# Down projection: where the row sums and the weights are made, how many buffers they have, and where x is added

### What is the reference?

```python
xn = layernorm(x)                                   # x: (4, 2048, 2048) f32
# attention block on xn: layernorm, QKV, RoPE, softmax, output projection, + xn
# feed-forward block on xn, weights are integers 0..255, ZERO_POINT = 128
g = xn @ ((gate_w - 128) * gate_scale[:, None]).T   # 8192 columns
u = xn @ ((up_w - 128) * up_scale[:, None]).T
h = silu(g) * u
ffn = h @ ((down_w - 128) * down_scale[:, None]).T  # 2048 columns
out = x + (attn(xn) + xn) + ffn
```

### Which lines change?

Five things change together. All row sums of the down stage are made by VectorE, none by GpSimd. Weights that are one block minus 128 are made by ScalarE; VectorE keeps the differences of two blocks. `wd` and `hd` have three buffers in place of two. The order of the products in the first group is swapped, and with it the engine that takes each bank; the last outputs of a half are scaled and added to sooner (the last eight partly before the last products, with `tail` tiles for the rest). And x with its normalised form is added in the output projection: pieces of x are loaded into three `xr` tiles, ScalarE scales them, and VectorE adds them to the product before the store to `accs`, so that the down stage loads `accs` alone.

```diff
-GROUPS = [[(0, (2, 3), (1024, 1536, "-")), (4, (3,), (0, 1024, "+"))],
+GROUPS = [[(0, (3,), (0, 1024, "+")), (4, (2, 3), (1024, 1536, "-"))],
...
-        self.wd = [[at(f"wd{i}{j}", [128, 1024], BF16, 87808 + 4096 * i + 2048 * j) for j in range(2)] for i in range(2)]
+        self.wd = [[at(f"wd{i}{j}", [128, 1024], BF16, o + 2048 * j) for j in range(2)]
+                   for i, o in enumerate((87808, 91904, 102144))]
         self.hd = [[at(f"hd{i}{j}", [128, 2, 512], BF16, o) for j, o in enumerate(os)]
-                   for i, os in enumerate(((96000, 98048), (100096, 157440)))]
-        self.xl = [at(f"xl{i}", [128, 512], F32, 102144 + 2048 * i) for i in range(3)]
-        self.accl = [at(f"accl{i}", [128, 512], F32, 108288 + 2048 * i) for i in range(3)]
-        self.dsc = [at(f"dsc{i}", [128, 512], F32, o) for i, o in enumerate((114432, 159488))]
+                   for i, os in enumerate(((96000, 98048), (100096, 157440), (106240, 108288)))]
+        self.xl = [at(f"xl{i}", [128, 512], F32, 110336 + 2048 * i) for i in range(3)]
+        self.dsc = [at(f"dsc{i}", [128, 512], F32, o) for i, o in enumerate((227072, 159488))]
+        self.tail = [at(f"tail{i}", [128, 512], F32, o) for i, o in enumerate((89856, 98048))]
...
+            e.wait_ge(self.s_wd, BY_DVE[before])
+            e.wait_ge(self.s_wa, BY_ACT[before])
...
-            e.wait_ge(self.s_wd, i + 1)
-            e.wait_ge(self.s_hv, COUNT["v"][i])
-            if COUNT["p"][i]:
-                e.wait_ge(self.s_hp, COUNT["p"][i])
+            e.wait_ge(self.s_wa, BY_ACT[i])
+            e.wait_ge(self.s_wd, BY_DVE[i])
+            e.wait_ge(self.s_hv, SUMS[i])
...
-    def sum_rows(self, e, i, engine):
-        k = i % 16
-        for j, by in MADE[i]:
-            if by != engine:
-                continue
-            if i < 2:
-                e.wait_ge(self.s_m, 7 * (NJ - 1))
-            else:
-                self.left(e, i - 2)
-            if i < 16 and k == 8:
-                e.wait_ge(self.s_h, 64)
-            if i < 16 and k > 8:
-                e.wait_ge(self.s_hb[k - 9], 32)
-            one, two, op = GROUPS[i // 16 % 4][j][2]
-            e.tensor_tensor(self.hd[i % 2][j][:, :, :], self.rows_of(k, one, 512), self.rows_of(k, two, 512),
-                            ALU.add if op == "+" else ALU.subtract).then_inc(self.s_hv if engine == "v" else self.s_hp, 1)
+    def room(self, e, i):
+        if i < 2:
+            e.wait_ge(self.s_m, 7 * (NJ - 1))
+        elif i == 2:
+            e.wait_ge(self.s_m, 7 * NJ)
+        else:
+            self.left(e, i - 3)
...
     def out_vector(self, e):
+        self.vmark(e.tensor_scalar(self.r1p[:, 0:NTO], self.rstd[:, 0:NTO], 1.0, None, ALU.add))
+        e.tensor_mul(self.nmr[:, 0:NTO], self.ngm[:, 0:NTO], self.rstd[:, 0:NTO]).then_inc(self.s_r1p, 1)
         self.rows_of_products(e, 0, 2)
         done = 2
-        for i in range(16):
+        for i in range(32):
             k = LATE[i]
+            e.wait_ge(self.s_po, i + 1)
             if k < 8:
-                e.wait_ge(self.s_po, i + 1)
                 e.tensor_add(self.early[k][:, :], self.po[i % 4][:, :], self.early[k][:, :]).then_inc(self.s_poa, 1)
-                if k in (0, 2, 4):
-                    self.rows_of_products(e, done, done + 1)
-                    done += 1
-        e.tensor_scalar(self.r1p[:, 0:NTO], self.rstd[:, 0:NTO], 1.0, None, ALU.add)
-        e.tensor_mul(self.nmr[:, 0:NTO], self.ngm[:, 0:NTO], self.rstd[:, 0:NTO]).then_inc(self.s_r1p, 1)
-        e.wait_ge(self.s_po, 24)
-        self.prep_first(e, 0)
-        self.prep_second(e, 0)
+                e.wait_ge(self.s_xn, i + 1)
+                e.wait_ge(self.s_poa, BEGUN[i])
+                e.tensor_add(self.early[k][:, :], self.early[k][:, :], self.xr[i % 3][:, :]).then_inc(self.s_pob, 1)
+            else:
+                n = WHOLE[i] - 1
+                if n >= 8:
+                    e.wait_ge(self.s_as[n % 8], 16 * (n // 8))
+                e.wait_ge(self.s_xn, i + 1)
+                e.tensor_add(self.xst[n % 8][:, :], self.po[i % 4][:, :], self.xr[i % 3][:, :]).then_inc(self.s_poe, 1)
+            if k in (0, 2, 4):
+                self.rows_of_products(e, done, done + 1)
+                done += 1
+            if i == 25:
+                self.prep_first(e, 0)
+            if i == 27:
+                self.prep_second(e, 0)
...
     def weights_vector(self, e, i):
-        if i < 2:
-            e.wait_ge(self.s_m, 7 * (NJ - 1))
-        else:
-            self.left(e, i - 2)
-        group = GROUPS[i // 16 % 4]
+        k, group = i % 16, GROUPS[i // 16 % 4]
+        self.room(e, i)
         for j, (_, parts, _) in enumerate(group):
-            for b in parts:
-                n = RAWS[i, b]
-                e.wait_ge(self.s_lr[n % 8], 16 * (n // 8 + 1))
-            raw, dst = [self.raw[RAWS[i, b] % 8] for b in parts], self.wd[i % 2][j]
-            if len(parts) == 1:
-                m = e.tensor_scalar(dst[:, :], raw[0][:, :], -128.0, None, ALU.add)
-            else:
-                m = e.tensor_tensor(dst[:, :], raw[0][:, :], raw[1][:, :], ALU.subtract)
-        m.then_inc(self.s_wd, 1)
-        self.sum_rows(e, i, "v")
+            if len(parts) == 2:
+                for b in parts:
+                    n = RAWS[i, b]
+                    e.wait_ge(self.s_lr[n % 8], 16 * (n // 8 + 1))
+                one, two = (self.raw[RAWS[i, b] % 8] for b in parts)
+                m = e.tensor_tensor(self.wd[i % 3][j][:, :], one[:, :], two[:, :], ALU.subtract)
+        if i // 16 % 4 < 3:
+            m.then_inc(self.s_wd, 1)
+        if i < 16 and k == 8:
+            e.wait_ge(self.s_h, 64)
+        if i < 16 and k > 8:
+            e.wait_ge(self.s_hb[k - 9], 32)
+        for j, (_, _, rows) in enumerate(group):
+            if len(rows) == 3:
+                one, two, op = rows
+                e.tensor_tensor(self.hd[i % 3][j][:, :, :], self.rows_of(k, one, 512), self.rows_of(k, two, 512),
+                                ALU.add if op == "+" else ALU.subtract).then_inc(self.s_hv, 1)
     def down_vector(self, e):
-        e.wait_ge(self.s_h, 64)
         n = 0
-        for i in range(1, STEPS + 1):
-            g = i // 16 - 1
-            if i % 16 == 1 and i > 16:
-                self.add_first(e, g)
-            if i < STEPS:
-                self.weights_vector(e, i)
-            if i % 16 == 1 and i > 16:
-                self.add_rest(e, g)
-            while n < 32 and DONE_STEP[n] == i < STEPS:
-                self.finish_vector(e, n)
+        for i in range(1, STEPS):
+            border = i % 16 == 2 and i > 16
+            if border:
+                self.add_first(e, i // 16 - 1)
+            self.weights_vector(e, i)
+            if border:
+                self.add_rest(e, i // 16 - 1)
+            while n < 32 and DONE_STEP[n] == i:
+                if n < 24:
+                    self.finish_vector(e, n)
+                else:
+                    self.before_vector(e, n)
                 n += 1
-        self.add_first(e, 7)
-        while n < 32:
-            if n == 28:
-                self.add_rest(e, 7)
-            self.finish_vector(e, n)
-            n += 1
+        for n in range(24, 32):
+            self.last_vector(e, n)
...
+    def last_vector(self, e, n):
+        _, q, slot = DONE[n]
+        dst = self.sums[slot]
+        tmp = self.tail[n % 2]
+        e.wait_ge(self.s_pg, self.products(7) + slot % 4 + 1)
+        if n >= 26:
+            e.wait_ge(self.s_fn, n - 1)
+        e.tensor_mul(tmp[:, :], self.bank[4 + slot % 4][:, :], self.dsc[q % 2][:, :]).then_inc(self.s_fm, 1)
+        e.wait_ge(self.s_pu, n - 23)
+        e.wait_ge(self.s_fm, n + 1)
+        e.tensor_add(dst[:, :], dst[:, :], tmp[:, :]).then_inc(self.s_fn, 1)
...
     def out_scalar(self, e):
+        e.wait_ge(self.s_r1p, 1)
+        e.wait_ge(self.s_ms, 512)
+        for q in range(2):
+            e.wait_ge(self.s_ws[q], 16 * 32)
+        for i in range(3):
+            self.load_xr(e, i)
+        for i in range(2):
+            self.xr_scalar(e, i)
         for i in range(32):
             t, fg = LATE[i] % NTO, LATE[i] // NTO
             dst = self.d["accs"][t * 128:(t + 1) * 128, fg * 512:(fg + 1) * 512]
+            if i + 2 < 32:
+                self.xr_scalar(e, i + 2)
             if fg == 0:
-                e.wait_ge(self.s_poa, BEGUN[i])
+                e.wait_ge(self.s_pob, BEGUN[i])
                 e.dma_start(out=dst, in_=self.early[t][:, :]).then_inc(self.s_ae, 16)
             else:
                 n = WHOLE[i] - 1
-                e.wait_ge(self.s_po, i + 1)
-                if n >= 8:
-                    e.wait_ge(self.s_as[n % 8], 16 * (n // 8))
-                e.activation(self.xst[n % 8][:, :], self.po[i % 4][:, :], AF.Copy).then_inc(self.s_poe, 1)
                 e.wait_ge(self.s_poe, n + 1)
                 e.dma_start(out=dst, in_=self.xst[n % 8][:, :]).then_inc(self.s_as[n % 8], 16)
```

(208 more changed lines are left out.)

### What did one profiled run look like?

One profiled execution on the slowest core, in us unless ns is written; L12 is line 12 of the kernel. 1 busy time (PEld: TensorE's weight loads), 2 busy tenths in 40 slices (PEclk: granted clock), 3 DMA queues, 4 the chain that ended last, 5 costly groups with the idle time before them and its releaser, 6 DMA issues.

```text
span 2402.2 us, 36348 instructions; the slowest of 8 cores (2378.6 to 2402.2 us)
## 1 busy us (share of the span) xinstructions
PE 2176.2 (91%) x10904; PEld 1078.3 (45%) x10904; DVE 1833.8 (76%) x1926; ACT 947.5 (39%) x1578; POOL 1014.0 (42%) x658
## 2 busy tenths in 40 slices
PE   6899999999999999999999999999987987437973
PEld 4656465564646554444444444444433432113331
DVE  7657869687696876289898989898866887436876
ACT  6556656666666673243434343434330000000001
POOL 4543434534434100045555545454544564324544
PEclk9999999999999999999999999999999999768997
DMA  9844362533525365422222233324257774426664
GB/s 293 231 110 104 77 147 62 151 94 89 137 52 138 113 151 123 123 88 88 88 84 93 80 105 92 127 91 125 93 134 226 210 199 143 131 71 193 209 189 145
DMA packets 146156, 312.39 MB, mean 130 GB/s; under 512 B 31408, under 2 KB 39728, under 8 KB 135216
## 3 DMA queue, kind: packets, MB, share of 16 engines
q1 hardware_dynamic: 127536, 276.50, 40.0%
q10 hardware_dynamic: 18432, 33.56, 5.5%
HBM read 265.44 MB, written 39.85 MB: 127 GB/s over the span
## 4 chain that ended last, share of the span: by engine, by line
PE 75%; DVE 11%; DMA 5%; issue 5%; SPq 1%; POOL 1%; ACT 1%; DVEq 0%; ACTq 0%; POOLq 0%
PE bank L901 32%; PE bank L932 10%; PE bank L758 10%; PE bank L753 9%; PE bank L826 4%; PE bank L883 4%; PE bank L791 4%; DMA raw<-dwp 3%; DVE rb L1183 1%; PE bank L837 1%; DVE wd L1281 1%; DVE sums L1371 1%; DVE wd L1283 1%; DVE sums L1309 1%; DVE tsum L1163 1%
## 5 line engine op out<-in xcount | busy, mean ns | idle before, releaser
L901 PE MATMUL bank<-bc,wc 128*128 128x512 bf16 x3584 | 773.7, 379 | 0.0
L901 PEld LDWEIGHTS bank<-bc,wc 128*128 128x128 bf16 x3584 | 350.7, 98 | 422.9
L1518 ACT ACTIVATE ebig<-bank,biasc 128x512 bf16<-128x512 f32 x512 | 348.4, 688 | 250.1 <-PE bank L791 243.6
L932 PE MATMUL bank<-wd,hd 128*128 128x512 bf16 x1280 | 324.3, 406 | 133.8 <-POOL hd L991 62.2
L758 PE MATMUL bank<-xn,wbf 128*128 128x512 bf16 x1536 | 379.1, 380 | 1.5 <-ACT q L1505 1.4
L1283 DVE TENSOR_TENSOR wd<-raw,raw 128x1024 bf16<-128x1024 bf16 x160 | 237.7, 1519 | 161.2 <-PE bank L932 115.1
L991 POOL TENSOR_TENSOR hd<-hall 128x1024 bf16<-128x1024 bf16 x110 | 239.5, 2178 | 239.6 <-PE bank L932 239.3
L932 PEld LDWEIGHTS bank<-wd,hd 128*128 128x128 bf16 x1280 | 128.5, 103 | 320.0 <-issue 199.7
L753 PE MATMUL bank<-wbf,xn 128*128 128x256 bf16 x2048 | 259.0, 273 | 0.6 <-ACT k L1505 0.6
L1738 POOL CAST wbf<-wf 128x512 bf16<-128x512 f32 x192 | 196.5, 1045 | 145.3 <-DMA wf<-wip 110.6
L758 PEld LDWEIGHTS bank<-xn,wbf 128*128 128x128 bf16 x1536 | 150.6, 98 | 185.6 <-issue 9.6
(11 more groups left out here) (108 smaller groups left out, 2642.7 us busy)
## 6 DMA issues: line engine op xcount, KB each, us to landing
raw<-dwp SPq DMA_DIRECT2D x288, 256.0 KB, 3.8
wf<-wip SPq DMA_DIRECT2D x192, 256.0 KB, 4.5
wr<-gbp SPq DMA_DIRECT2D x32, 1024.0 KB, 5.5
wr<-ubp SPq DMA_DIRECT2D x32, 1024.0 KB, 5.9
xt<-xb SPq DMA_DIRECT2D x16, 1024.0 KB, 11.2
wf<-wop SPq DMA_DIRECT2D x64, 256.0 KB, 4.5
wobs<-wst SPq DMA_DIRECT2D x64, 128.0 KB, 4.0
wob<-wobs SPq DMA_DIRECT2D x4, 2048.0 KB, 10.7
```

What stands on the lines that cost most here:

```text
L901: m = e.matmul(self.bank[n % 8][:, :], self.wc[j % 2][:, w * 1024 + c * 128:w * 1024 + (c + 1) * 128], self.bc[b][:, c, :], start=(c == 0) ...
L932: m = e.matmul(self.bank[first + t][:, :], src, self.wd[i % 2][j][:, o * 512:(o + 1) * 512], start=(k == 0 and o == 0), stop=(k == 15 and ...
L1518: e.activation(self.ebig[:, kb * 512:kb * 512 + 512], self.psc[n % 2][:, :], AF.Exp, bias=self.biasc[g % 2][:, hh:hh + 1], scale=SCALE).th ...
```

### How long did it take before?

| what | value |
|---|---|
| median time | 2400.08 us |
| the profiled execution: its time, its span | 2403.72 us, 2402.2 us |
| spans of the 8 cores | 2378.6 to 2402.2 us |
| TensorE busy (share of the span) | 2176.2 us (91%) |
| VectorE, ScalarE, GpSimd busy | 1833.8, 947.5, 1014.0 us |
| chain that ended last: TensorE, VectorE, DMA, issue | 75%, 11%, 5%, 5% |
| HBM read, written | 265.44 MB, 39.85 MB |

### What happened to the run time?

The kernel now needs 3.8% less time.

The changed kernel takes 2311.41 us (median of all 4 runs), against 2401.83 us for the kernel before in the same session: ratio 0.9615, 95% interval 0.9589 to 0.9641. It is faster by some 90 us, about half of what was forecast.

The account below looks back on a forecast made before the run. TensorE was to set the down stage's pace: 396 us of products, 12 opening, 12 borders, 12 last short group, 14 tail, together 446 us, 178 less; 5 us allowed for the output projection. Forecast 2230 us, from 2203 to 2280.

Parts of the forecast that it names:

- The down stage: Stage from about 1778 us to the end, 624 us before: forecast 446 us after the change, 178 less.
- 1792 products: TensorE's products in the down stage, at 0.221 us each without gaps: 396 us.
- this opening: Start of the down stage, where rows of h and weights are loaded together: about 12 us.
- The tail behind the last product: End of the down stage after its last product, 29 us before: 14 us forecast.
- the borders of the groups and the last short group: In the down stage: 12 us for seven borders, 12 for the last short group with its finishing and loads.
- Its mechanism: Down stage: without GpSimd at work, VectorE's operations come near 0.57 us, not 2.28; three take 1.7 us against 3.5 of products.
- The rival: Down stage: VectorE's slow operations are its own, 320 cost 480 us, kernel near 2405 us; slower by over 0.2%: chance 0.03.
- The output projection: Load, scaling, addition and store of x through three tiles may hold TensorE up during short products: 5 us allowed.
- The waits for weights: Down stage: a three-block step asks for 786 KB in 3.5 us, about 225 GB/s against 198; may add some waits.

### Why the forecast had the direction but half the size

The forecast was 2230 us (2203 to 2280); 2311 us came. It held that the down stage, 624 us, would fall to 446 us, and allowed 5 us for the output projection, where x is now loaded, scaled and added.

**The main cause of the measured outcome** is a gain of 176 us in the down stage (623.4 to 447.8 us in the two profiles), for the larger part because GpSimd's row sums no longer hold up VectorE and TensorE there, less 80 us that were lost ahead of it, 65 of them in the output projection, where x is loaded one piece at a time. With the old output projection and x left out, the changed kernel took 2232.6 us; the new one costs it 78 us.

**The down stage: right in total, partly by luck.** Its sum was 446 us; it took 447.8. Term by term: 1792 products at 0.214 us are 383 us (396 forecast). The first 256 products, while rows of h and weights are loaded together, took 78.5 us where 55 are dense, so this opening costs 24 us, not 12: VectorE waited 25 us for weights there with the DMA engines busy to 0.90 (285 GB/s), and the granted clock was 0.86 in the first 40 us. The tail behind the last product took 13.5 us (14 forecast). What is left for the borders of the groups and the last short group is 27 us (24 forecast). The errors in the products and in the opening cancel.

**Its mechanism: right, and shown.** The forecast took VectorE's slow operations (up to 2.28 us in the chain) for an effect of GpSimd's running beside them. It expected 0.57 us without GpSimd, from a piece of the chain that is shorter than a whole operation; in the changed kernel VectorE's differences take 0.70 us, its sums 0.72, which still fits beside the products. With the load order mended and GpSimd's row sums put back as idle work that nobody waits for, VectorE's differences took 1.29 us, and the kernel 2336 us in place of 2264. With all row sums given to VectorE in the kernel before, and nothing else changed, the time fell by 4% (2291 and 2315 us against 2399 us). The rival, that VectorE's slowness is its own and the kernel would end near 2405 us, is refuted by that run. The Trainium skill, page "SBUF — State Buffer", sections "SBUF: two separate sides" and "Who interferes with whom", states a rule that fits: a VectorE operation with two inputs in SBUF contends with a GpSimd operation that reads SBUF, and the one that comes second is blocked for the whole instruction of the first, while ScalarE never waits for anyone. The trace agrees: between 1940 and 2300 us of the kernel before a difference took 0.68 us at least, 0.69 in the median and 2.61 at most, a little under a free one plus one GpSimd sum (0.69 + 2.12 us in the median); ScalarE's plain weights took 1.148 us without and 1.147 us with GpSimd at work.

**The other parts of the down stage.** Two buffers instead of three cost 24 to 31 us, of which 23 are longer waits of TensorE at the borders of the groups and for row sums. The tail is 14.7 us shorter; with the row sums moved alone it stays at 30 us, so it is another part of the change that shortens it; the one that acts there is the scaling and adding of the last eight outputs ahead of time, which was not run alone. With some 105 us for moving the sums alone, that makes about 145 to 150 of 176 us; the rest (plain weights on ScalarE, the new order, no x in the finishing) was not separated, and the parts need not add up.

**The output projection: wrong, and this step failed.** The forecast said that load, scaling, addition and store "through three tiles may hold TensorE up during the short products" and allowed 5 us, without following one piece of x through that chain. But ScalarE does its instructions in order, and in each turn the scaling of piece i + 2, which waits for its landing, stands ahead of the load of piece i + 3. So behind the first three, one load is in flight at a time: landings of 3 to 10 us fill some 155 us in a row (934 to 1089 us), against 88 us that the stage took before. It grew to 153 us, with TensorE waiting 46 us for banks and its products slower (419 ns on average, 379 in the median before) at a granted clock of 0.67 to 0.91. The gate stage behind it lost another 10: its first banks were still waiting for x, 7.6 us, and between 1080 and 1090 us, between those waits, the granted clock was 0.50 to 0.52, the lower level of 1.2 GHz. With the scaling moved behind the load, and nothing else, the kernel took 2264 us (2257 to 2271), and the stage 124 us. So the order accounts for more than half of the 78 us, with two loads in flight in place of one. The remaining 31 us or so are still in the first half of the stage: the first load starts when VectorE's attention work has ended, 12 us after the first product, since ScalarE waits there for two tiles that only the scaling needs, and landings grow to 6.4 us in the median, one of them 16.3 us. Which of these weighs most was not isolated.

**The waits for weights: small.** The forecast feared that 225 GB/s of weights might add waits. Behind the opening TensorE waited 15.6 us in all, all of it for VectorE's operations, with 232 GB/s in a dense stretch; loads came late for VectorE (49 us of its idle time in the stage, 25 of them in the opening), and behind the opening the only late load of weights in the chain of waits is one at a border of two groups, where TensorE then stood 4.9 us.

### What carries over to other kernels?

How many loads were in flight was set here by where the issuing engine's next wait stood, not by the number of tiles: follow one turn of that engine's program and see what it waits for between two issues. When work moves into a stage that was dense, cost that stage with the same care as the one that is relieved; here 176 us were won in one and 80 lost in the other. And where VectorE shows two durations for one form, 0.69 us in the median and 2.6 us at most, look at what GpSimd does at the slow ones before counting VectorE as full.

### What did the runs show of the hardware that was not expected?

A 256 KB load of x landed in 3.1 to 10.2 us (median 4.6) with one in flight, and in 3.9 to 16.3 us (median 6.4) with two in flight beside the other loads, so overlapping gave less than the count of loads suggests. GpSimd's sums that nobody waits for cost 72 us in 2336; they took 2.34 us on average, against 2.18 us for GpSimd's sums in the kernel before, where VectorE made fewer.
